# Cross-attention: another order of TensorE's matmuls within a batch

**Profiler page.** The page is one execution under the profiler, slowest core; times in us unless marked ns, Lnnn a source line. Parts: engine busy times, 40 slices in busy tenths (PEclk is TensorE's granted clock), DMA queues, the critical chain, the costliest instruction groups (busy, mean ns, idle before and its releaser), DMA issues.

```text
span 966.7 us, 19875 instructions
## 1 busy us (share of the span) xinstructions
PE 850.0 (88%) x5733; PEld 626.2 (65%) x5733; DVE 639.2 (66%) x1499; ACT 448.3 (46%) x1432; POOL 496.4 (51%) x679
## 2 busy tenths in 40 slices
PE   0699999999799999999999999999896899999930
PEld 0244444445588888888888888888774777777720
DVE  5477777775658778888778878778633453443337
ACT  1134333333246654546654546654563445554420
POOL 7444444421223565555565555566634466666654
PEclk9999999999899999999999999999998999999975
DMA  7766666672830111101111101111314644444346
GB/s 211 187 177 175 170 166 166 157 243 82 254 111 7 45 45 45 39 33 44 44 44 44 38 33 44 44 45 45 116 45 134 194 137 134 132 115 130 118 174 266
DMA packets 77834, 107.07 MB, mean 111 GB/s; under 512 B 11207, under 2 KB 60622, under 8 KB 77521
## 3 DMA queue, kind: packets, MB, share of 16 engines
q1 hardware_dynamic: 61248, 74.14, 27.1%
q0 software_dynamic: 10560, 24.80, 7.3%
q10 hardware_dynamic: 5968, 7.42, 2.5%
HBM read 62.73 MB, written 47.77 MB: 114 GB/s over the span
## 4 chain that ended last, share of the span: by engine, by line
PE 57%; DVE 14%; issue 11%; POOL 9%; DMA 4%; ACT 2%; SPq 2%; POOLq 0%; DVEq 0%; ACTq 0%
PE banks L288 12%; PE banks L331 11%; POOL y_rows L1603 6%; PE banks L302 5%; PE banks L990 4%; PE banks L994 4%; PE banks L320 4%; DVE r_sin L435 3%; PE banks L311 2%; PE banks L1006 2%; PE banks L959 2%; PE banks L1012 2%; PE banks L1284 2%; DVE negmax L843 2%; POOL tick_p L185 1%
## 5 line engine op out<-in xcount | busy, mean ns | idle before, releaser
L549 POOL TENSOR_TENSOR gu<-r_cos,r_sin 128x512 f32<-128x512 f32 x80 | 102.3, 1279 | 174.1 <-DVE r_sin L435 174.1
L288 PE MATMUL banks<-h_t,wq_sb 128*128 128x128 f32 x1024 | 127.5, 278 | 3.6 <-DVE r_sin L435 3.4
L288 PEld LDWEIGHTS banks<-h_t,wq_sb 128*128 128x128 f32 x1024 | 120.5, 192 | 15.5 <-issue 8.1
L1074 ACT ACTIVATE gu<-banks 128x1024 f32<-128x1024 f32 x64 | 65.6, 1024 | 138.1 <-PE banks L994 138.1
L843 DVE TENSOR_REDUCE negmax<-banks 128x2 f32<-128x512 f32 x128 | 84.7, 684 | 54.3 <-PE banks L959 52.6
L1603 POOL DMA_INDIRECT y_rows<-wo_sb,wkv_sb x96 | 95.8, 998 | 41.4 <-POOL tick_p L185 36.3
L331 PE MATMUL banks<-wo_sb,gu 128*128 128x256 f32 x512 | 117.0, 381 | 0.0
L435 DVE TENSOR_TENSOR r_sin<-banks,tab 64x512 f32<-64x512 f32 x160 | 110.2, 689 | 5.0
L1284 PE MATMUL banks<-gu,wo_sb 128*128 x384 | 103.0, 391 | 0.1
L331 PEld LDWEIGHTS banks<-wo_sb,gu 128*128 128x128 f32 x512 | 94.7, 190 | 11.8 <-ACT gu L409 0.2
L387 ACT ACTIVATE pr<-banks,fnegmax 128x128 f32<-128x128 f32 x256 | 90.3, 369 | 18.8 <-DVE fnegmax L446 18.8
(11 more groups left out here) (171 smaller groups left out, 1692.2 us busy)
## 6 DMA issues: line engine op xcount, KB each, us to landing
wkv_sb<-x_rows SPq DMA_DIRECT2D x96, 129.0 KB, 2.3
x_rows<-blank SPq DMA_DIRECT2D x32, 258.0 KB, 4.6
gu<-y_rows SPq DMA_DIRECT2D x16, 512.0 KB, 10.1
gu<-q_dram SPq DMA_DIRECT2D x32, 192.0 KB, 3.7
gu<-k_dram SPq DMA_DIRECT2D x32, 192.0 KB, 4.0
dn<-in_wed SPq DMA_DIRECT2D x1, 4096.0 KB, 24.2
k_dram<-gu SPq DMA_DIRECT2D x48, 64.0 KB
q_dram<-gu SPq DMA_DIRECT2D x48, 64.0 KB
```

The lines of the kernel that those rows point to most:

```text
L288: last = nc.tensor.matmul(pj_b[c % 2][:, j * S:(j + 1) * S], w[:, t, at:at + D], h_t[:, t], start=(t == 0), stop=(t == KT - 1))
L549: nc.gpsimd.tensor_tensor(dst.rearrange("p h s -> p (h s)"), r_cos[:], r_sin[:], ALU.add).then_inc(fs["rope"], 1)
L1074: nc.scalar.activation(probs[:, unit], t_b[unit % 2].rearrange("p j (t l) -> p j t l", t=2), ACT.Exp, scale=XD ** -0.5).then_inc(xs["exp"], 1)
```

**Timings so far.**

| | before |
|---|---|
| time, median of 3 runs | 966.94 us (966.46 to 967.31) |
| the profiled execution | 968.9 us, its span 966.7 us |
| TensorE matmul busy over the span | 850.0 us (88%) |
| TensorE matmul busy, 72.5 to 230 us (of 157.5) | 145.5 us |
| VectorE, ScalarE busy in that stretch | 121.2 us, 61.0 us |
| granted TensorE clock in that stretch | 1.00 |
| first weighing of a batch, start in the chain | 147.66 and 160.09 us: 12.43 us a batch |
| end of the shifted scores, start of projections only | about 236 us |

**Computes.**

```python
def _L0_xattn_ref(q, k, v, gamma):          # q, k, v: (16, 128, 256)
    qh = q.reshape(B, 8, 16, 256)
    kh = k.reshape(B, 8, 16, 256)
    vh = v.reshape(B, 8, 16, 256)
    qk = jnp.einsum('bhdq,bhdl->bhql', qh, kh) / sqrt(16)
    sm = jax.nn.softmax(qk, axis=-1)
    ret = jnp.einsum('bhql,bhdl->bhdq', sm, vh)
    return gamma * ret.reshape(B, 128, 256)
x = x + jnp.tanh(g_xattn[0]) * _L0_xattn_ref(_layernorm(x), ctx_2048, ctx_2048, gamma)
x = x + jnp.tanh(g_ffn[0]) * _L0_ffn_ref(_layernorm(x), ...)      # not touched
```

**Modification.** In the body of a batch, score pair 2 goes ahead of the first shifted unit (it stood behind the second). The fourth shifted unit goes ahead of the first weighing and of pair 5. The first weighing is cut in two functions with the same matmuls: pair 6 stands between its rows and its sums, pair 7 behind its sums. VectorE takes the maximum of pair 2 right after that of pair 1, ahead of the division of the batch before.

```diff
--- before.py
+++ after.py
@@ -927,10 +927,9 @@
                 split_maxima(dve, b)
                 next_maxima(0)
                 keep_maxima(dve, b)
-                next_maxima(1)
+                next_maxima(1, 2)
                 if not first:
                     divide(dve, b - 1)
-                next_maxima(2)
                 next_maxima(3)
                 if not first:
                     residual(dve, b - 1)
@@ -996,7 +995,10 @@
             last.then_inc(xs["tscores"], 1)
 
         def weigh_values(pe, b, u, par):
-
+            weigh_rows(pe, b, u, par)
+            weigh_sums(pe, b, u, par)
+
+        def weigh_rows(pe, b, u, par):
             pe.wait_ge(xs["exp"], 4 * b + 2 * par + 2)
             if par == 0 and later(b):
                 pe.wait_ge(xs["ret"], b)
@@ -1006,6 +1008,8 @@
                     nc.tensor.matmul(pv_b[r:r + 32, 0:XL], v_t[:, u, par, t, r:r + 32],
                                      probs[:, 2 * par + strip // 2, strip % 2, t],
                                      start=(par == 0 and t == 0), stop=(par == 1 and t == 1), skip_group_check=True)
+
+        def weigh_sums(pe, b, u, par):
             for t in range(2):
                 for strip in range(4):
                     r = 32 * strip
@@ -1040,20 +1044,22 @@
                 if last:
                     pe.wait_ge(xs["max"], XH * NB)
                     pe_head_transpose(pe, 0)
-                ahead(1)
+                ahead(1, 2)
                 shifted_scores(pe, b, j, 0)
                 project(0)
                 shifted_scores(pe, b, j, 1)
                 project(1)
-                ahead(2, 3)
+                ahead(3)
                 shifted_scores(pe, b, j, 2)
                 if not last:
                     transpose_values(pe, b + 1, (j + 1) % RING)
                 ahead(4)
-                weigh_values(pe, b, j % 2, 0)
+                shifted_scores(pe, b, j, 3)
                 ahead(5)
-                shifted_scores(pe, b, j, 3)
-                ahead(6, 7)
+                weigh_rows(pe, b, j % 2, 0)
+                ahead(6)
+                weigh_sums(pe, b, j % 2, 0)
+                ahead(7)
                 project(2)
 
             body(0, 0, first=True)
```

**Effect.** Run time went up by 2.6%.

| | before | after |
|---|---|---|
| time, median of 4 runs | 966.7 us (965.45 to 967.31) | 996.03 us (986.02 to 1005.33) |
| ratio | | 1.0255, interval 1.0209 to 1.0301 |
| profiled execution | | 993.1 us, span 991.0 us |
| granted TensorE clock, mean over the span | 0.971 | 0.948 |

The times of after scatter far more than those of before, and they go with the clock: the four executions had spans of 983.9, 991.0, 996.8 and 1003.2 us at mean clocks of 0.958, 0.948, 0.940 and 0.932. The ratio leaves the longest of them out as disturbed, while 996.03 us is the median of all four, so the two medians alone would give 3%.

A forecast was written before the change was run, and what follows sets the result against it. TensorE was taken to set the pace in cross-attention, 12.43 us a batch. Net 0.35 to 0.4 us over 14 batches (5.2 us) plus the last batch made nearly 6 us, taken as 5: 962.0 us, range 958.5 to 965.8.

The forecast's parts named there:

- the two waits: TensorE in cross-attention: 0.57 us before the next batch's first score pair, 0.38 us before the first shifted unit; 0.95 us a batch.
- the 0.35 to 0.4 us that I gave it net: Cross-attention batch: 0.5 to 0.6 us gained, less the cost of the cut weighing; over 14 batches 5.2 us.
- VectorE's sequence is fixed at about 3.16 us: From its start to the first shifted unit; started about 0.33 us sooner, it lets TensorE reach that unit 0.33 us sooner.
- a little for the split: Transposition of the maxima, once hidden, now waits a little, so the gain is 0.5 to 0.6 us a batch, not 0.95.
- The sum: Net gain over 14 batches, 5.2 us, plus most of the last batch's 0.8 us wait: nearly 6 us, taken as 5.
- The rival that I named: Two new 32-to-128-column matmul changes cost 0.41 us each, 0.82 us a batch; near 971 us; slower by over 0.2%: chance 0.09.
- the 0.1 to 0.2 that I had allowed: Cut weighing: of 0.41 us idle weight load after 32-column matmuls, perhaps 0.1 to 0.2 us costs time, once more a batch.
- The last batch: Its second weighing waits 0.8 us for the fourth unit's exponential; moving that unit before the first weighing frees most of it.

The follow-up runs named there:

- the kernel without any gap: Changed kernel, with GpSimd starting its split of a query batch only when VectorE has split the maxima of the batch under way: 956.0 us, ratio to before 0.9911.

**Why the prediction was wrong.**

**The main cause.** The changed kernel took 996.03 us instead of 966.7 (ratio 1.0255) because the fourth shifted unit, moved ahead of the first weighing, also moved GpSimd's passes onto VectorE's split of the maxima, the four small operations that cut the maxima into three parts before TensorE transposes them. ScalarE scales the query rows of a later batch behind the exponential of that unit, and GpSimd starts when it has them. Beside GpSimd the four split operations took 2.2 us instead of 1.2, TensorE stood waiting for up to 1.0 us in a batch, and after some of these stands its clock fell to 1.2 GHz for about 10 us. With one wait added that starts GpSimd behind the split, and nothing else altered, the changed kernel took 956.0 us, 0.9% less than the kernel before, and its clock stayed full through the cross-attention. With only the fourth unit put back to its old place it took 965.65 us.

**Right: the two waits go.** The forecast was that TensorE's waits before score pair 0 (0.57 us) and before the first shifted unit (0.38 us) would vanish or be filled. The trace of the changed kernel has neither. With GpSimd kept away a batch took 11.65 us against 12.43, a gain of 0.78 us and twice the 0.35 to 0.4 us that I gave it net. Not all of this gain is shown to be the new order's, as that kernel also has a shorter split than the kernel before (0.8 against 1.23 us).

**Wrong: "VectorE's sequence is fixed at about 3.16 us".** I took the time from the start of the last maximum to the first shifted unit from the kernel before and held it fixed. In the changed kernel it was 4.15 us (78.18 to 82.33), and with GpSimd behind the split 2.77 us (87.87 to 90.64). It holds four operations of 0.17 us each that grow to between 0.5 and 0.7 us when they begin beside a GpSimd pass. The row that gave the hint was in the trace of before: there, too, the last of the four took 0.60 us, and that one alone began while a pass ran. I had looked at which waits the new order removes on TensorE, and not at what the earlier exponential sets off on ScalarE and GpSimd. The transposition of the maxima, forecast to wait "a little for the split", waited 1.0 us, and instead of gaining 0.4 us a batch lost 0.6.

The Trainium skill, "SBUF — State Buffer", section "Who interferes with whom", says that VectorE and GpSimd share a pair of SBUF ports, that casts in VectorE's two-port mode and operations with two SBUF inputs contend for it with GpSimd, and that the second to issue is blocked until the first is done. The trace agrees: the casts took 0.72 and 0.53 us and the subtraction of line 858 0.65 us, each ending as a GpSimd pass of 0.7 us ended, while the reduction of line 843, which reads PSUM, kept its 0.69 us beside the same passes.

**Wrong: the clock.** The sum had no term for the clock; it took the 1.00 of the kernel before for granted. It was the larger loss. Of 24.3 us between the spans, 17.5 are the difference to a kernel that had the same slow batch (13.05 us) but three more computations of score pair 0 in the gap, and kept its clock at 1.00 through the cross-attention (974.7 us). A batch with the clock down took 16.7 us instead of 13.03. What TensorE did before the clock fell: both weighings of 32-column matmuls close together (75.4 to 80.2 us in the batch shown), a stand, and then 2 to 3 us of full matmuls; the fall at about 96.5 us followed the stand that ended at 94.25. The four stands ahead of the four falls were 1.00, 1.01, 0.49 and 0.45 us long, so the length of the stand alone does not tell where the clock falls, and not every stand of 1.0 us was followed by a fall. Tight work wasn't it, as the kernel without any gap kept the full clock. Nor were the neighbouring weighings alone, since that same kernel has them too. Nor were the stands alone: the kernel before stood for 0.95 us in each batch, in two pieces, and the kernel with the fourth unit put back for 0.7 us, both at the full clock and both with their weighings apart (4.8 and 4.9 us from start to start, against 2.9 us in the changed kernel). So the stand and the neighbouring weighings go together with the falls. Why only some stands are followed by one is left open here, and as the mean clock differs from run to run (0.932 to 0.958), the times of the changed kernel scatter by 19 us.

The Trainium skill, "TensorE: Matmul & The Clock Gate", section "What's actually happening", says that activity releases the throttle and that TensorE runs at 1.2 GHz or 2.4 GHz by how busy it has been. The added matmuls that kept the clock up agree with it.

**The rival that I named did not happen.** I had feared that each change between 32-column and 128-column matmuls would cost 0.41 us, for 971 us in all. The cut weighing takes 2.00 us in the chain instead of 1.86, so the cut cost 0.14 us a batch, within the 0.1 to 0.2 that I had allowed. With the cut and the early pair 2 kept but the fourth unit put back, the kernel took 965.65 us, the same as before.

**The last batch** was to lose its wait of 0.8 us before the second weighing. That term held: between 48 and 270 us the changed kernel has no wait of TensorE for an exponential.

**What to carry to other kernels.**

When an instruction is moved earlier, follow its result through every engine: here the unit's exponential released ScalarE, then GpSimd, and GpSimd met VectorE at a moment when TensorE depended on it. Look for operations in the trace whose duration differs from one instance to the next, as the small ones of 0.17 and 0.60 us did, and check which other engine runs beside the slow instances. A stand of 1 us or less beside narrow matmuls can cost far more than itself through the clock (here 3.7 us in a batch), so read the granted clock in windows and not the busy share, which read 100% at half clock.

**What the runs showed of the hardware.**

- VectorE's casts and subtractions on 128x16 in SBUF take 0.17 us alone and up to 0.72 us beside a GpSimd pass over 128x256; with GpSimd kept away all four took 0.17 to 0.18 us.
- The granted clock fell to 0.50 although TensorE stood for only 1.0 us at a time (4.89 us busy of 6 in the window before the fall), and it stayed there for about 10 us of work without a gap.
- Extra matmuls made a kernel faster: 974.7 us with six more in each batch, against 996.03 us without.
